# Two layers on one Trainium2 core: layer 0's swap transfers shared between SyncE and ScalarE, the attention mask in two halves, and the first layer by signs in two passes

## The chip, the core and the metric

The kernel runs on one core of a Trainium2 chip. The metric is the device time of one execution in microseconds (us), as the median of several. A span is the time from the first to the last instruction of a profiled execution. Engines: TensorE (PE; PEld is its weight load), VectorE (DVE), ScalarE (ACT), GpSimd (POOL) and SyncE (SP), which here only issues transfers. ACTq and SPq are the issues of transfers by ScalarE and by SyncE.

## The reference, cut to what matters

Layer 0 works on 32 batches of 256 tokens of 128 features. A layer norm feeds two branches that are added to the input: attention and a feed-forward part.

```python
q = (x @ Wq.T).reshape(b, s, NH, HD).transpose(0, 2, 1, 3)    # 16 heads of 64
k = (x @ Wk.T).reshape(b, s, NKV, HD).transpose(0, 2, 1, 3)   # 4 heads
q = _apply_rope(q, cos, sin); k = _apply_rope(k, cos, sin)    # x*cos + [-x2, x1]*sin
scores = einsum('bhtd,bhsd->bhts', qi, ki) * mask             # causal, decaying, no softmax
out = attention(...) @ Wo.T
# feed-forward part
alpha = mean(abs(w), axis=1); bw = alpha * sign(w)            # for w1 (512 x 128) and w2
h = gelu(x @ bw1.T + b1); out = h @ bw2.T + b2
```

The rotary embedding needs each head's two halves of 32 rows swapped. Row j of the first weight matrix is sign(w1[j]) times one number alpha[j]. A second layer follows (a convolution with gates, and a mixture of experts), which the change does not touch.

## The kernel before, in words

**Stages.** A setup block loads and prepares weights: it makes alpha, the signs and the binarised w1 and w2 (lines 209 to 229), turns them on TensorE and copies them out on ScalarE (lines 200 to 205). Then comes layer 0 (`layer0_block`), the convolution and routing, the experts, and a last stage that mixes and combines.

**Layer 0.** Each engine has its own hand-written order of work, `body(b, ...)`, for batch b; `iterations` runs it for b from -1 to B + 1, with the middle batches in a hardware loop of two bodies. Work of three batches overlaps: body b does the attention of batch b (`cur`), prepares batch b + 1 (`nxt`) and finishes batch b - 1 (`prev`; `old` is one more back). Engines wait for each other only through counting semaphores, and each engine works strictly in its own order.

**Items.** A batch has five items of 128 x 512: one of keys (k) and four quarters of queries (q0 to q3). In body b come q2 and q3 of batch b, then k, q0 and q1 of batch b + 1. Each item goes this way. TensorE projects it into bank_q (`project`, lines 486 to 488: high x high, high x low, low x high parts, so three passes stand for one exact product). ScalarE copies it to head_rows (`copy_item`, line 628), which also needs the item before the last to be joined, as there are two buffers. SyncE swaps the halves by four transfers of 32 rows (`turn`, line 387) to head_turned. VectorE multiplies head_rows by the cosines (`cosine`, line 741), and, when the four transfers have landed, head_turned by the sines, and adds (`join`, lines 748 and 751).

**Attention.** For each quarter TensorE makes the scores of two pairs j (`scores`, line 509), each into its own bank_s; VectorE multiplies each by the decay mask (`mask`, line 737); TensorE multiplies by the values (`values`, line 521); ScalarE copies out (`copy_out`, line 632). Before, scores of a quarter wait until both masks of the quarter before are done.

**Feed-forward part.** `first_layer` multiplies the normed tokens by bw1 in three passes, 12 products for the four blocks of 128 hidden rows; ScalarE applies gelu with bias (line 668); TensorE's `second_layer` (line 529) adds into bank_m0, with `heads_out` (line 534) on top.

**The end of batch b - 1 in body b.** ScalarE norms the rows (xn2, line 677) and squares them (line 684); TensorE turns xn2 (lines 606, 608) into m0; ScalarE copies x2T and the high part x2T_back_high (lines 694, 695), VectorE subtracts for the low part (line 801). One body later TensorE multiplies x2T by the gate (line 555) into the same m0, and VectorE makes logits (line 764). TensorE's second layer, which writes m0, waits for that:

```python
                if prev:
                    pe.wait_ge(gh_ready, 2 * b)
                    reach(pe, lg_ready, b - 1)
                    second_layer(0)
```

**VectorE's order around the change** (body b): moments of batch b + 1 (lines 724, 728), mask(b, 0), logits, join q1, cosine q2, low part of xnT (line 773), mask(b, 1), join q2, cosine q3, x plus result (line 783), moments, mask(b, 2), join q3, cosine k, cosine q0, join k, mask(b, 3), join q0, cosine q1, low part of x2T_back (line 801).

**ScalarE's order** (body b): copy values, copy q2, norm xn (line 646), xnT high, copy values, copy q3, copy k, copy values, copy q0, four gelus, xn2, squares, copy values, copy q1, x2T, x2T_back_high, h_rows, v_rows.

Of the kernel before, what the change touches and what calls it, by code (L numbers as in the profile page):

```python
# [25 lines left out]
P = 128  # L26
# [59 lines left out]
def layer0_loads(ctx, nc, d, w):  # L86
# [11 lines left out]
    wv = flat[0][:, at:at + NKV * HD]  # L98
    at += NKV * HD
    w["bw1T"] = flat[0][:, at:at + HID]  # L100
    w["wtap"] = flat[1][:, 0:TAPS * CH].rearrange("p (k h) -> p k h", k=TAPS)
# [27 lines left out]
def setup_block(nc, d, w):  # L129

    with ExitStack() as ctx:
# [8 lines left out]
        ta, tb = sb("sign_pos", [P, HID]), sb("sign_neg", [P, HID])  # L140
        alpha = sb("alpha", [P, HB + 1])
        bw = sb("bw_rows", [P, 2, HID])
# [49 lines left out]
        @block.scalar  # L192
        def _(act):
            act.wait_ge(s_in, 16 * len(loads))
            nc.scalar.activation(dt[:], ld[:], ACT.Exp).then_inc(s_exp, 1)
            nc.scalar.activation(s4[:, 0, :], lar[:].rearrange("p c n -> p (c n)"), ACT.Exp).then_inc(s_exp, 1)
            act.wait_ge(s_areal, 1)
            nc.scalar.activation(s4[:, 4, :], s4[:, 2, :], ACT.Exp).then_inc(s_exp, 1)
            act.wait_ge(s_sinarg, 1)
            nc.scalar.activation(s4[:, 7, :], s4[:, 5, :], ACT.Sin).then_inc(s_sin, 1)  # L200
            nc.scalar.activation(s4[:, 8, :], s4[:, 6, :], ACT.Sin).then_inc(s_sin, 1)
            act.wait_ge(s_turn, 1)
            nc.scalar.activation(w["bw1T"], pt[0][:], ACT.Copy).then_inc(s_cp, 1)
            act.wait_ge(s_turn, 2)
            nc.scalar.activation(w["bw2T"][:], pt[1][:], ACT.Copy).then_inc(s_cp, 1)

        @block.vector
        def _(dve):
# [11 lines left out]
            for m, src in ((0, w1[:].rearrange("p c d -> p (c d)")), (1, w2[:])):  # L220
                step(v.tensor_scalar(ta[:], src, 0.0, None, ALU.is_gt))
                step(v.tensor_scalar(tb[:], src, 0.0, None, ALU.is_lt))
                step(v.tensor_tensor(ta[:], ta[:], tb[:], ALU.subtract))
                for c in range(HB):
                    a = alpha[:, c:c + 1] if m == 0 else alpha[:, HB:HB + 1]
                    q = slice(c * P, (c + 1) * P)
                    step(v.scalar_tensor_tensor(tb[:, q], ta[:, q], a, src[:, q], ALU.mult, ALU.subtract))
                v.tensor_tensor(bw[:, m, :], tb[:], src, ALU.add).then_inc(s_bw, 1)
                dve.wait_ge(s_bw, m + 1)
# [53 lines left out]
def layer0_block(nc, d, w):  # L283
    with ExitStack() as ctx:
# [10 lines left out]
        wq, wqh, wql, wk, wkh, wkl, wv, wvh, wvl, wo, rope_c, rope_s, decay, b1, b2, gate, rmsw, ident, flip, rownum = w["layer0"]  # L295
        bw1h, bw1l = w["bw1h"], w["bw1l"]
        loads, s_w, s_x = w["layer0_loads"], w["s_weights"], w["s_x"]
# [77 lines left out]
        def _(sp):  # L375
# [8 lines left out]
            def turn(item, at):  # L384
                sp.wait_ge(item_copied, item + 1)
                for to, start in ((0, 32), (32, 0), (64, 96), (96, 64)):
                    sp.dma_start(rot[at][to:to + 32], raw[at][start:start + 32]).then_inc(turned[at], 16)
# [91 lines left out]
        def _(pe):  # L479
# [21 lines left out]
            def scores(b, u, par):  # L501
                n = QUARTERS * b + u
                pe.wait_ge(item_ready, q_item(b, u) + 1)
                reach(pe, mask_ready, 2 * n)
                for j in range(2):
                    for c in range(TPS):
                        for h in range(2):
# [29 lines left out]
            def first_layer(bank, half, par):  # L537
                for c in range(2):
                    rows = slice((2 * half + c) * P, (2 * half + c + 1) * P)
                    last = product(bank[:, c * S:(c + 1) * S], bw1h[:, rows], bw1l[:, rows], xnTh[par][:], xnTl[par][:])  # L540
                last.then_inc(f_done, 1)
# [79 lines left out]
        def _(act):  # L621
# [3 lines left out]
            def copy_item(item, at):  # L625
                act.wait_ge(item_done, item + 1)
                reach(act, item_ready, item - 1)
                a.activation(raw[at][:].rearrange("p j t -> p (j t)"), bank_q[:], ACT.Copy).then_inc(item_copied, 1)  # L628

            def copy_out(n, u, dst):  # L630
# [3 lines left out]
            def body(b, par, cur, prev, nxt, old):  # L634
# [28 lines left out]
                if cur:  # L663
                    for half in range(2):
                        act.wait_ge(f_done, 2 * b + half + 1)
                        for c in range(2):
                            k = 2 * half + c
                            last = a.activation(gh[:, k, :], (m1, m0)[half][:, c * S:(c + 1) * S], ACT.Gelu, bias=b1[:, k:k + 1])
                        last.then_inc(gh_ready, 1)
# [38 lines left out]
        def _(dve):  # L708
            v = nc.vector
            dve.wait_ge(s_w, 16 * len(loads))  # L710

            parts = ((wk, wkh, wkl), (wv, wvh, wvl), (wq, wqh, wql), (w["bw1T"], bw1h, bw1l))
            for whole, high, low in parts:
# [16 lines left out]

            def mask(b, u):
                n = QUARTERS * b + u
                for j in range(2):
                    dve.wait_ge(s_done, 2 * n + j + 1)
# [18 lines left out]
            def body(b, par, cur, prev, nxt, old):  # L753
# [39 lines left out]
                if cur:  # L793
                    mask(b, 3)
                if nxt:
                    join(q_item(b + 1, 0), slot_of(nb, 1), qs[0], landed(b + 1, nb, 1))
                    cosine(q_item(b + 1, 1), slot_of(nb, 2), qs[1])
                if prev:
# [724 lines left out]
def build_program(nc, d):  # L1523
    with ExitStack() as ctx:
# [14 lines left out]
        with ExitStack() as first:  # L1539
            w["bw1h"] = first.enter_context(nc.sbuf_tensor("bw1T_high", [P, HID], F32R))  # L1540
            w["bw1l"] = first.enter_context(nc.sbuf_tensor("bw1T_low", [P, HID], F32R))
            w["bw2T"] = first.enter_context(nc.sbuf_tensor("bw2T", [P, HID], F32))
# [73 lines left out]
```

## Time and profile before

| | |
|---|---|
| runs of before | 1622.38, 1624.4, 1625.57 us; median 1624.4 us |
| the profiled execution | 1623.25 us |
| its span | 1621.3 us |
| mean granted clock of TensorE | 0.982 of full |
| busy share of the span | PE 90%, PEld 79%, DVE 62%, ACT 39%, POOL 29% |

The profiled execution is 1.15 us under the median. It is read by its timelines: each row of a timeline is one instruction, or several alike merged (x4), with its start, its duration and, in brackets, how long its engine had been idle and what ended that. Instructions of one engine overlap a little, so starts are compared with starts. "issue" as the end of an idle time means that no other engine's work was seen to end it; the engine's own sequencer was busy or waited there.

### The profile page before, as it was taken

What the parts mean: (1) busy time and instruction counts of PE and PEld (TensorE: products, weight loads), DVE (VectorE), ACT (ScalarE), POOL (GpSimd) and SP (SyncE); (2) the same over time, 40 slices, a digit from 0 to 9 for tenths busy, and PEclk for the clock granted to TensorE, in tenths of its full rate; (3) what the DMA queues carried; (4) which work ended last, traced back from release to release, by engine and by line L of the source; (5) the groups of instructions that cost most, each with busy time, mean ns of one, the idle gap of its engine ahead of it and who ended that gap; (6) DMA issues with size and microseconds to landing.
All of it is one profiled execution on the core that took longest, in us unless ns stands there. A gap on an engine that the chain in (4) does not pass through costs nothing. (4 is left out here: it accounts for less than half of the span.)

```text
span 1621.3 us, 39869 instructions
## 1 busy us (share of the span) xinstructions
PE 1464.4 (90%) x12452; PEld 1282.6 (79%) x12453; DVE 1008.3 (62%) x2288; ACT 635.3 (39%) x1413; POOL 469.7 (29%) x708
## 2 busy tenths in 40 slices
PE   0699999999999999999996999766699999999898
PEld 0588888888888888888885788644599999999787
DVE  5488787887878878788783489322244444444355
ACT  1244344443444434444342223211244444444365
POOL 2112121222212222122121067672133333333332
PEclk9999999999999999999998899899799999999999
DMA  8123332323323233232332433999611111111176
GB/s 258 41 71 78 89 91 73 88 75 88 92 73 88 75 88 91 74 88 75 88 91 80 142 113 118 314 361 303 182 49 47 48 47 46 49 46 49 36 240 177
DMA packets 180979, 175.13 MB, mean 108 GB/s; under 512 B 25687, under 2 KB 155482, under 8 KB 180698
## 3 DMA queue, kind: packets, MB, share of 16 engines
q1 hardware_dynamic: 156474, 142.80, 31.0%
q0 software_dynamic: 8448, 17.58, 3.0%
q10 hardware_dynamic: 16016, 14.23, 2.8%
q8 instruction: 23, 0.38, 0.1%
q14 instruction: 18, 0.15, 0.0%
HBM read 84.45 MB, written 48.12 MB: 82 GB/s over the span
## 5 line engine op out<-in xcount | busy, mean ns | idle before, releaser
L737 DVE TENSOR_TENSOR probs<-bank_s,decay 128x768 f32<-128x768 f32 x256 | 233.0, 951 | 7.2 <-PE bank_s L509 6.5
L509 PE MATMUL bank_s<-q_roped,k_roped 64*128 64x256 f32 (+1 forms) x2048 | 204.8, 340 | 14.5 <-DVE q_roped L751 14.5
L1359 POOL DMA_INDIRECT scratch_shares<-slot_result,slot_home x136 | 130.2, 957 | 297.4 <-DVE slot_home L1335 292.5
L509 PEld LDWEIGHTS bank_s<-q_roped,k_roped 64*128 64x128 f32 x2048 | 168.8, 189 | 46.3 <-issue 21.5
L521 PE MATMUL bank_av<-probs,v_rows 128*64 128x256 f32 (+1 forms) x2048 | 195.8, 334 | 0.2 <-ACT attn_outT L632 0.2
L632 ACT ACTIVATE attn_outT<-bank_av 128x512 f32<-128x512 f32 x128 | 76.7, 599 | 253.4 <-PE bank_av L521 253.4
L521 PEld LDWEIGHTS bank_av<-probs,v_rows 128*64 128x64 f32 x2048 | 127.6, 137 | 53.2 <-issue 1.4
L1338 DVE TENSOR_TENSOR slot_rowsT_low<-bank_rowsT,slot_rowsT_high 128x128 fp32r<-128x128 f32 x136 | 39.7, 292 | 208.8 <-ACT slot_rowsT_high L1314 208.8
L1310 ACT ACTIVATE silu_a<-bank_a 128x448 f32<-128x448 f32 x136 | 74.0, 544 | 220.9 <-PE bank_g L1267 220.9
L628 ACT ACTIVATE head_rows<-bank_q 128x512 f32<-128x512 f32 x160 | 95.7, 598 | 161.3 <-PE bank_q L488 139.1
L446 POOL TENSOR_SCALAR ln_var_eps<-ln_mean_var 128x2 f32<-128x2 f32 x64 | 14.3, 223 | 483.2 <-issue 269.2
L943 POOL DMA_INDIRECT scratch_slot_in<-h_rows,slot_of_choice x128 | 127.9, 999 | 85.7 <-DVE slot_of_choice L1091 47.0
L1289 PE MATMUL bank_result<-w2T,hiddenT 112*128 x1088 | 145.8, 277 | 5.8 <-issue 5.7
L1289 PEld LDWEIGHTS bank_result<-w2T,hiddenT 112*128 112x128 f32 x1088 | 132.1, 192 | 11.2 <-issue 11.1
L534 PE MATMUL bank_m<-woT,attn_outT 128*128 128x128 f32 x1024 | 124.8, 275 | 0.0
L534 PEld LDWEIGHTS bank_m<-woT,attn_outT 128*128 128x128 f32 x1024 | 119.5, 192 | 0.0
L748 DVE TENSOR_TENSOR head_turned<-head_turned,rope_sin 128x512 f32<-128x512 f32 x160 | 109.5, 684 | 5.1 <-DMA head_turned<-head_rows 4.7
L751 DVE TENSOR_TENSOR q_roped<-q_roped,head_turned 128x512 f32<-128x512 f32 x128 | 98.8, 772 | 13.3
L741 DVE TENSOR_TENSOR q_roped<-head_rows,rope_cos 128x512 f32<-128x512 f32 x128 | 88.4, 691 | 20.9 <-ACT head_rows L628 17.0
L974 PE MATMUL bank_x<-taps_then_toeplitz,conv_in_high 128*128 128x256 f32 x256 | 79.6, 311 | 13.7 <-DMA conv_in_low<-scratch_x2T_low 13.7
L486 PE MATMUL bank_q<-xnT_high,wq_high 128*128 128x256 f32 x256 | 85.5, 334 | 1.4 <-ACT head_rows L628 1.4
L1342 DVE TENSOR_TENSOR hidden<-bank_g,silu_a 128x448 f32<-128x448 f32 x136 | 83.5, 614 | 1.5 <-ACT silu_a L1310 1.5
(267 smaller groups left out, 3277.1 us busy)
## 6 DMA issues: line engine op xcount, KB each, us to landing
head_turned<-head_rows SPq DMA_DIRECT2D x640, 64.0 KB, 2.0
toeplitz<-scratch_kpad SPq DMA_DIRECT2D x24, 1024.0 KB, 10.8
scratch_slot_in<-zero_rows SPq DMA_DIRECT2D x34, 264.0 KB, 2.8
slot_rows<-scratch_slot_in SPq DMA_DIRECT2D x136, 66.0 KB, 1.8
taps_then_toeplitz<-scratch_kpad SPq DMA_DIRECT2D x8, 1024.0 KB, 11.2
expert_shares<-scratch_shares SPq DMA_DIRECT2D x32, 256.0 KB, 4.1
x<-in_x SPq DMA_DIRECT2D x8, 512.0 KB, 7.3
scratch_x2T<-x2T SPq DMA_DIRECT2D x32, 128.0 KB, 1.8
```

Of the source, the lines that this page charges most:

```text
L486: t.matmul(out, high, other_high, start=True, stop=False)
L509: last = t.matmul(bank_s[j][:, h, c * S:c * S + S - c * P], kf[par][r, u // 2, c * P:(c + 1) * P], qs[u][r, j, c * P:S], start=True, stop= ...
L521: last = t.matmul(bank_av[h * HD:(h + 1) * HD, j * S + c * P:(j + 1) * S], vb[:, c, g * HD:(g + 1) * HD], pp[u % 2][:, j, h, c * S:c * S + ...
L534: last = t.matmul(m0[:, q], oT[at][:, k, q], wo[:, k, :], start=False, stop=(k == PAIRS - 1))
L628: a.activation(raw[at][:].rearrange("p j t -> p (j t)"), bank_q[:], ACT.Copy).then_inc(item_copied, 1)
L737: v.tensor_tensor(pp[u % 2][:, j], bank_s[j][:, :, 0:SCW], decay[:, 2 * u + j], ALU.mult).then_inc(mask_ready, 1)
L741: v.tensor_tensor(dst[:], raw[at][:], rope_c[:].unsqueeze(1).to_broadcast([P, 2, S]), ALU.mult).then_inc(cos_done, 1)
L748: v.tensor_tensor(rot[at][:], rot[at][:], rope_s[:].unsqueeze(1).to_broadcast([P, 2, S]), ALU.mult).then_inc(sin_done, 1)
L751: v.tensor_tensor(dst[:], dst[:], rot[at][:], ALU.add).then_inc(item_ready, 1)
L943: g.indirect_dma_start(d["slot_in"], bass.IndirectOffsetOnAxis(ap=slot[:, k, t:t + 1], axis=0), hrows[:, t, :], None).then_inc(sent, 16)
L1289: last = t.matmul(bank_o[par][:, 0:P], aT[par][:, k, :], w2[:, bass.ds(e, 1), k, :].rearrange("p a n -> p (a n)"), start=(k == 0), stop=(k ...
L1359: g.indirect_dma_start(d["shares"], bass.IndirectOffsetOnAxis(ap=home[at][:, 0:1], axis=0), orow[ring][:], None).then_inc(stored[ring], 16)
```

## The change

It has four parts, all in layer 0 and its setup. (1) Of the four transfers that swap an item's halves, SyncE keeps the two for rows 64 to 127; ScalarE issues the other two right behind its own copy of the item, after waiting for that copy. (2) Scores of pair j now wait for the mask of pair j of the quarter before, and not for both; VectorE's mask(b, 3) is done in two parts, with the join of q0 of the next batch between them. (3) The first layer multiplies by the signs alone, which the engine's reduced format holds exactly, so one pass with the high and one with the low part of the tokens replace three: 8 products for 12; alpha comes in as the scale of gelu. (4) The setup makes signs only for w1, alpha stays in memory for the whole of layer 0, the split of bw1 into high and low goes, and for w2 one instruction does what four did.

```diff
@@ -200,7 +198,7 @@
             nc.scalar.activation(s4[:, 7, :], s4[:, 5, :], ACT.Sin).then_inc(s_sin, 1)
             nc.scalar.activation(s4[:, 8, :], s4[:, 6, :], ACT.Sin).then_inc(s_sin, 1)
             act.wait_ge(s_turn, 1)
-            nc.scalar.activation(w["bw1T"], pt[0][:], ACT.Copy).then_inc(s_cp, 1)
+            nc.scalar.activation(w["sign1T"][:], pt[0][:], ACT.Copy).then_inc(s_cp, 1)
             act.wait_ge(s_turn, 2)
             nc.scalar.activation(w["bw2T"][:], pt[1][:], ACT.Copy).then_inc(s_cp, 1)
 
@@ -220,12 +218,12 @@
             for m, src in ((0, w1[:].rearrange("p c d -> p (c d)")), (1, w2[:])):
                 step(v.tensor_scalar(ta[:], src, 0.0, None, ALU.is_gt))
                 step(v.tensor_scalar(tb[:], src, 0.0, None, ALU.is_lt))
-                step(v.tensor_tensor(ta[:], ta[:], tb[:], ALU.subtract))
-                for c in range(HB):
-                    a = alpha[:, c:c + 1] if m == 0 else alpha[:, HB:HB + 1]
-                    q = slice(c * P, (c + 1) * P)
-                    step(v.scalar_tensor_tensor(tb[:, q], ta[:, q], a, src[:, q], ALU.mult, ALU.subtract))
-                v.tensor_tensor(bw[:, m, :], tb[:], src, ALU.add).then_inc(s_bw, 1)
+                if m == 0:
+                    v.tensor_tensor(bw[:, m, :], ta[:], tb[:], ALU.subtract).then_inc(s_bw, 1)
+                else:
+                    step(v.tensor_tensor(ta[:], ta[:], tb[:], ALU.subtract))
+                    step(v.scalar_tensor_tensor(tb[:], ta[:], alpha[:, HB:HB + 1], src, ALU.mult, ALU.subtract))
+                    v.tensor_tensor(bw[:, m, :], tb[:], src, ALU.add).then_inc(s_bw, 1)
                 dve.wait_ge(s_bw, m + 1)
 
 
@@ -293,7 +291,7 @@
 
         x1, logits = w["x1"], w["logits"]
         wq, wqh, wql, wk, wkh, wkl, wv, wvh, wvl, wo, rope_c, rope_s, decay, b1, b2, gate, rmsw, ident, flip, rownum = w["layer0"]
-        bw1h, bw1l = w["bw1h"], w["bw1l"]
+        sign1T, alpha = w["sign1T"], w["alpha"]
         loads, s_w, s_x = w["layer0_loads"], w["s_weights"], w["s_x"]
         mhalf = sb("minus_half", [P, TPS])
         zero = sb("zero_rows", [P, 4, ROW])
@@ -383,7 +381,7 @@
 
             def turn(item, at):
                 sp.wait_ge(item_copied, item + 1)
-                for to, start in ((0, 32), (32, 0), (64, 96), (96, 64)):
+                for to, start in ((64, 96), (96, 64)):
                     sp.dma_start(rot[at][to:to + 32], raw[at][start:start + 32]).then_inc(turned[at], 16)
 
             def body(b, par, cur, prev, nxt, old):
@@ -501,8 +499,8 @@
             def scores(b, u, par):
                 n = QUARTERS * b + u
                 pe.wait_ge(item_ready, q_item(b, u) + 1)
-                reach(pe, mask_ready, 2 * n)
                 for j in range(2):
+                    reach(pe, mask_ready, 2 * n - 1 + j)
                     for c in range(TPS):
                         for h in range(2):
                             r = slice(h * HD, (h + 1) * HD)
@@ -537,7 +535,9 @@
             def first_layer(bank, half, par):
                 for c in range(2):
                     rows = slice((2 * half + c) * P, (2 * half + c + 1) * P)
-                    last = product(bank[:, c * S:(c + 1) * S], bw1h[:, rows], bw1l[:, rows], xnTh[par][:], xnTl[par][:])
+                    out = bank[:, c * S:(c + 1) * S]
+                    t.matmul(out, sign1T[:, rows], xnTh[par][:], start=True, stop=False)
+                    last = t.matmul(out, sign1T[:, rows], xnTl[par][:], start=False, stop=True)
                 last.then_inc(f_done, 1)
 
             def body(b, par, cur, prev, nxt, old):
@@ -626,6 +626,9 @@
                 act.wait_ge(item_done, item + 1)
                 reach(act, item_ready, item - 1)
                 a.activation(raw[at][:].rearrange("p j t -> p (j t)"), bank_q[:], ACT.Copy).then_inc(item_copied, 1)
+                act.wait_ge(item_copied, item + 1)
+                for to, start in ((0, 32), (32, 0)):
+                    act.dma_start(rot[at][to:to + 32], raw[at][start:start + 32]).then_inc(turned[at], 16)
 
             def copy_out(n, u, dst):
                 act.wait_ge(av_done, n + 1)
@@ -665,7 +668,8 @@
                         act.wait_ge(f_done, 2 * b + half + 1)
                         for c in range(2):
                             k = 2 * half + c
-                            last = a.activation(gh[:, k, :], (m1, m0)[half][:, c * S:(c + 1) * S], ACT.Gelu, bias=b1[:, k:k + 1])
+                            last = a.activation(gh[:, k, :], (m1, m0)[half][:, c * S:(c + 1) * S], ACT.Gelu, bias=b1[:, k:k + 1],
+                                                scale=alpha[:, k:k + 1])
                         last.then_inc(gh_ready, 1)
                 if prev:
                     act.wait_ge(rs2, b)
@@ -709,7 +713,7 @@
             v = nc.vector
             dve.wait_ge(s_w, 16 * len(loads))
 
-            parts = ((wk, wkh, wkl), (wv, wvh, wvl), (wq, wqh, wql), (w["bw1T"], bw1h, bw1l))
+            parts = ((wk, wkh, wkl), (wv, wvh, wvl), (wq, wqh, wql))
             for whole, high, low in parts:
                 v.tensor_copy(high[:], whole).then_inc(s_split, 1)
             for i, (whole, high, low) in enumerate(parts):
@@ -728,9 +732,9 @@
                     last = v.bn_aggr(mv[:, n, c, :], st[:, n, c, :])
                 last.then_inc(ready, 1)
 
-            def mask(b, u):
+            def mask(b, u, pairs=(0, 1)):
                 n = QUARTERS * b + u
-                for j in range(2):
+                for j in pairs:
                     dve.wait_ge(s_done, 2 * n + j + 1)
                     if j == 0:
                         reach(dve, av_done, n - 1)
@@ -791,9 +795,12 @@
 
                     join(k_item(b + 1), slot_of(nb, 0), kf[nb], landed(b + 1, nb, 0))
                 if cur:
-                    mask(b, 3)
+                    mask(b, 3, pairs=(0,))
                 if nxt:
                     join(q_item(b + 1, 0), slot_of(nb, 1), qs[0], landed(b + 1, nb, 1))
+                if cur:
+                    mask(b, 3, pairs=(1,))
+                if nxt:
                     cosine(q_item(b + 1, 1), slot_of(nb, 2), qs[1])
                 if prev:
                     dve.wait_ge(backh_ready, b)
@@ -1537,8 +1544,8 @@
              "conv_b": sb("conv_b_row", [2, CH]), "pick": sb("pick_half", [2, 2])}
         w["x2T_all"] = w["h_rows"][:].rearrange("p t e -> p (t e)")[:, 0:B * S].rearrange("p (b t) -> p b t", b=B)
         with ExitStack() as first:
-            w["bw1h"] = first.enter_context(nc.sbuf_tensor("bw1T_high", [P, HID], F32R))
-            w["bw1l"] = first.enter_context(nc.sbuf_tensor("bw1T_low", [P, HID], F32R))
+            w["sign1T"] = first.enter_context(nc.sbuf_tensor("sign1T", [P, HID], F32R))
+            w["alpha"] = first.enter_context(nc.sbuf_tensor("alpha", [P, HB + 1], F32))
             w["bw2T"] = first.enter_context(nc.sbuf_tensor("bw2T", [P, HID], F32))
             layer0_loads(first, nc, d, w)
             setup_block(nc, d, w)
```

Before this, the diff only takes bw1T out of the loaded weights and puts alpha into memory that lives as long as layer 0.

## Rows read from the trace of the kernel before

**Rows 1.** The loop: one line's instructions (count, ns each, first and last start).
```profile
L783 DVEq FUSED_REGOPS  x28: 69/69/69, 148.6 to 833.6; - x28
```

**Rows 2.** Busy time in 500 to 600 us: PE, PEld, DVE, ACT, POOL, then clock.
```profile
500.00:600.00 100.00, 98.55 (x924) 85.31 (x922) 79.35 (x144) 44.46 (x108) 21.59 (x48) 1.00 0.32 84
```

**Rows 3.** Timeline of TensorE, one iteration: start us, us, engine, line [idle before].
```profile
508.27 0.19 PEld L486 LDWEIGHTS bank_m<-xnT_high,bw1T_high 128*128 128x128 f32 x1
...
509.57 0.19 PEld L488 LDWEIGHTS bank_m<-xnT_high,bw1T_low 128*128 128x128 f32 x1
...
513.66 0.27 PE L606 MATMUL bank_m<-ident,xn 128*128 128x128 f32 x1
...
515.30 1.58 PE L509 MATMUL bank_s<-q_roped,k_roped 64*128 64x256 f32 x16 [0.34 <-DVE q_roped L751]
...
518.26 0.61 PE L555 MATMUL bank_m<-gateT,x2T 128*128 128x8 f32 x4
...
519.62 0.57 PE L529 MATMUL bank_m<-bw2T,gelu_h 128*128 128x128 f32 x3
```

**Rows 4.** Timeline of ScalarE, the same iteration.
```profile
508.89 0.60 ACT L628 ACTIVATE head_rows<-bank_q 128x512 f32<-128x512 f32 x1 [0.60 <-DVE q_roped L751]
...
509.38 1.56 ACT L668 ACTIVATE gelu_h<-bank_m,b_cols 128x256 f32<-128x256 f32 x4
...
510.81 0.90 ACT L677 ACTIVATE xn<-x,ln_shift,ln_rstd 128x128 f32 x2
...
512.25 0.19 ACT L684 ACTIVATION_READ_ACCUMULATOR squares<-xn 128x1 f32 x1
...
512.97 0.60 ACT L632 ACTIVATE attn_outT<-bank_av 128x512 f32<-128x512 f32 x1 [0.53 <-PE bank_av L521]
...
513.86 0.60 ACT L628 ACTIVATE head_rows<-bank_q 128x512 f32<-128x512 f32 x1 [0.30 <-PE bank_q L488]
...
514.74 0.38 ACT L695 ACTIVATE x2T_back_high<-bank_m 128x256 fp32r<-128x256 f32 x1
```

**Rows 5.** Timeline of VectorE, the same iteration.
```profile
511.52 1.81 DVE L737 TENSOR_TENSOR probs<-bank_s,decay 128x768 f32<-128x768 f32 x2
...
515.70 0.41 DVE L801 TENSOR_TENSOR x2T_back_low<-bank_m,x2T_back_high 128x256 fp32r<-128x256 f32 x1
...
516.85 1.82 DVE L737 TENSOR_TENSOR probs<-bank_s,decay 128x768 f32<-128x768 f32 x2
...
519.11 0.37 DVE L764 TENSOR_SCALAR logits<-bank_m,ln_rstd 128x8 f32 x2 [0.43 <-PE bank_m L555]
```

**Rows 6.** The swap transfers of line 387: ns of one issue (min/median/max), and us to landing.
```profile
L387 SPq DMA_DIRECT2D head_turned<-head_rows x640: 507/591/1981, 51.5 to 858.3; - x160
...
DMA to landing us min/median/max: 1.9/2.0/3.7
```

**Rows 7.** Timeline of the last stage: ScalarE issues two transfers, then its next instruction.
```profile
1557.80 1.20 ACTq L1481 DMA_DIRECT2D out_x<-x_rows  x2
...
1559.05 1.09 ACT L1469 ACTIVATE y_turns<-conv_out 128x512 f32<-128x512 f32 x1 [1.28 <-issue]
```

**Rows 8.** ScalarE's own issues elsewhere in the kernel: ns min/median/max of one.
```profile
L1481 ACTq DMA_DIRECT2D out_x<-x_rows x64: 546/615/941, 1548.3 to 1618.9; - x64
...
L1298 ACTq DMA_DIRECT2D w2T<-in_w2T x1: 384/384/384, 1132.6 to 1132.6; - x1
```

**Rows 9.** Timeline of the last stage: issues of SyncE and ScalarE side by side.
```profile
1605.46 0.46 SPq L1417 DMA_DIRECT2D expert_shares<-scratch_shares  x1
...
1605.50 0.55 ACTq L1481 DMA_DIRECT2D out_x<-x_rows  x1
...
1562.88 0.86 ACTq L1481 DMA_DIRECT2D out_x<-x_rows  x1
```

**Rows 10.** Groups by line, 100 to 840 us: ScalarE without and with a scale per row.
```profile
L684 ACT ACTIVATE squares<-xn 128x128 f32<-128x128 f32 x58 | 17.5, 302 | 0.9
...
L698 ACT ACTIVATE h_rows<-xn,ln_rstd 128x128 f32 (+1 forms) x58 | 20.2, 406 | 0.0
```

More of the change, by code:

```diff
@@ L98, in layer0_loads @@
     wv = flat[0][:, at:at + NKV * HD]
-    at += NKV * HD
-    w["bw1T"] = flat[0][:, at:at + HID]
     w["wtap"] = flat[1][:, 0:TAPS * CH].rearrange("p (k h) -> p k h", k=TAPS)
@@ L140, in setup_block @@
         ta, tb = sb("sign_pos", [P, HID]), sb("sign_neg", [P, HID])
-        alpha = sb("alpha", [P, HB + 1])
+        alpha = w["alpha"]
         bw = sb("bw_rows", [P, 2, HID])
```

## The prediction

> **What bounds the kernel now.** I read the page's slices first: layer 0 fills about 50 to 880 us and is one loop. Its period comes from one instruction that is issued once per loop body: 28 of them between 148.6 and 833.6 us, so 685.0 / 27 = 25.37 us a batch [rows 1]. In a stretch of that loop TensorE is busy 98.6% of the time, VectorE 79%, ScalarE 44%, at a granted clock of 1.00 [rows 2]. So TensorE bounds the loop, and ScalarE looks half idle. That share is an average. I therefore took the timelines of the three engines over one batch, and there the slack is uneven. In the second half of a batch (508 to 519 us) ScalarE runs almost without a break: copy of q0, four gelus, the two norms, the squares, a copy of values, copy of q1, x2T and x2T_back_high; its only waits are 0.53 and 0.30 us, both for TensorE [rows 4]. VectorE then takes x2T_back_high and subtracts (515.70), does the moments, the mask of the next batch's first scores (516.85 to 518.67), waits 0.43 us for TensorE's gate product, and makes the logits (519.11 to 519.48) [rows 5]. TensorE's second layer overwrites that bank, so it waits for lg_ready and starts at 519.62 [rows 3]; its weight load comes at 519.59. This is the chain I price: ScalarE, then VectorE, then TensorE, with little slack in it.
>
> **The change part by part.** All of it is against the profiled execution, 1623.25 us (span 1621.3); the median of the runs is 1624.4, 1.15 more.
>
> First layer: 12 products become 8. The first and the twelfth weight load are 508.27 and 509.57 [rows 3], 1.30 / 11 = 0.118 us apart, so four fewer are 0.47 us of TensorE a batch. It is on TensorE's path.
>
> Mask split and finer wait: the q0 join goes ahead of the second half of mask(b, 3). The pair of masks ran 511.52 to 513.33 [rows 5], so the join can start 0.9 us sooner, and TensorE's 0.34 us wait for q_roped ahead of the scores at 515.30 [rows 3] goes. What is queued behind: the second mask half, done near 514.7, before values needs it at 516.8. Cost nothing. Together TensorE could save 0.81 us a batch, if nothing else became late.
>
> Half of the swap transfers go to ScalarE. SyncE's issue takes 0.51 to 0.59 us and lands 2.0 us later [rows 6]; two instead of four in a row bring the last landing forward by 1.2 us. In the steady loop the q0 landing was hidden up to 513.3 and is now wanted at 512.4; two issues from 509.51 give 510.0 + 2.0 = 512.1, in time. The price stands on ScalarE. Each copy is now followed by a wait for the copy itself and two issues, with everything else of ScalarE queued behind. The nearest rows are ScalarE's own issues in the last stage: two took 1.20 us, and its next instruction started 0.05 us after their end, having idled 1.28 us for nothing else [rows 7]. So an issue holds the engine. Median and minimum of one are 0.615 and 0.546 us, the cheapest elsewhere 0.384 us [rows 8]; the pair is bounded by 0.77 below and, if SyncE's two go first each time, by 2.40 above. I take 1.20, the row of the same kind and count. A gain from it is excluded, since ScalarE issued nothing here before.
>
> Of the five pairs a batch, those after q3 and k fall into idle time of ScalarE of over 2 us, and that after q2 ahead of the first norm ends before TensorE, itself late, wants it. Those after q0 and q1 are on the chain.
>
> Gelu with a scale per row: with a scale from memory an activation of 128 x 128 takes 406 ns, without 302 [rows 10]. I take 0.1 us for each of four, bounds 0 and 0.2.
>
> Now the walk, in the times of this batch. Copy of q0 ends at 509.49 as before (it waits for VectorE's q3 join, which has not moved). Issues until 510.71, gelu from 510.76 instead of 509.38: 1.38 late [rows 4]. With 0.4 of gelu the squares end at 512.44 + 1.78 = 514.22 instead of 512.44, the slack of 0.53 and 0.30 is used up, and the copies follow at 514.22 and 0.49 later at 514.71; q1's copy ends at 515.31. Issues from 515.33 to 516.53, x2T at 516.58, x2T_back_high 0.28 later at 516.86, done 517.24 instead of 515.12. VectorE's subtraction starts at 517.26 instead of 515.70, 1.56 late. Moments and mask move with it, the mask ends at 520.23, the logits at 520.57, and TensorE starts the second layer 0.11 later as before: 520.68 against 519.59. That is **1.09 us later a batch**; TensorE's own 0.81 is inside it, spent on waiting. From the second layer on, TensorE leads again as it did, so the loop closes at 25.37 + 1.09 = 26.46 us.
>
> The whole: the gate product exists from batch 2 to 31, 30 batches: 30 x 1.09 = 32.7. Against it, the first items wait for landings, which come 1.2 us sooner (about 1.5 us on the path before the first scores), batch 0 saves 0.81, and the last first layer 0.47: together 2.8. The setup's fewer VectorE steps end under SyncE's loads and GpSimd's taps: nothing. After layer 0 nothing changes. 1624.4 + 32.7 - 2.8 = **1654 us**.
>
> **A rule weighed.** SyncE and ScalarE now start on the same signal. Beside each other they took 0.46 and 0.55 us, neither longer than alone, though one second issue took 0.86 instead of about 0.62 [rows 9]. So I count the issues as parallel. The Trainium skill (Perfetto Trace Analysis, section on the HWDGE DMA instruction) says that an issuing sequencer first locks the one descriptor generator for exclusive use. Taken whole, that makes the four issues follow one another; the rows agree with it only now and then. The rival below gives what it would cost.
>
> **The rivals.**
> Issues that exclude each other: the pair on ScalarE costs between 1.44 (0.24 more, as once in rows 9) and 2.40. The walk has two pairs in it, so a full exclusion adds 2 x 1.20 = 2.4 a batch: 30 x 3.49 = 105 and 1726 us; half of it gives 1690. For it: both engines wait for one semaphore, every time. Against: most neighbouring issues in the last stage were not stretched.
> ScalarE's issue costs the engine nothing (it comes from the sequencer while the copies run): then the chain stays where it was and VectorE's 0.43 us wait is what can be cashed, up to TensorE's 0.81: 31 x 0.44 = 14 plus 1.5 for the head gives 1609, at most 31 x 0.81 + 1.5 = 27, 1598. **Faster.** It decides from a price per pair under about 0.65 us with the gelu cost, 0.85 without (1.09 less 0.4, halved, under 1.20). For it: no row shows ScalarE issuing in this loop, and as a share of time it has room. Against: the idle 1.28 us of rows 7.
> A middle price: the cheapest issue of rows 8, a pair for 0.77. 1.09 - 2 x 0.43 = 0.23 a batch, 1629; without the gelu cost -0.17, 1616. Near no change.
> That the change doesn't do what it says, the landing being no earlier: then q0 is joined at 513.3 and scores start near 515; ScalarE's chain ends later still, so 1654 stands.
>
> **How the numbers follow.** Own case: 0.65, from pair 1.13 and gelu 0 (1.09 - 0.14 - 0.4 = 0.55, 1638) to pair 1.44 and gelu 0.2 (1.09 + 0.48 + 0.4 = 1.97, 1681). Exclusion 0.13 (1681 to 1726), middle 0.10 (1616 to 1629), free issue 0.12 (1598 to 1610). A measurement of this kernel tells 0.2%, 3.2 us, from no change. Faster: 0.12 + 0.03 of the middle = 0.15; the same 0.05; slower 0.65 + 0.13 + 0.02 = 0.80. The range takes the own case, the middle above 1622 and exclusion up to 1695: **1622 to 1695**, leaving out 0.12, 0.03 and about 0.05.
>
> **What would show it.** Right: in the loop, ACTq issues of 1.1 to 1.3 us after each copy; gelu starting 1.3 us after the end of q0's copy; VectorE waiting over 1 us for x2T_back_high; TensorE idle by over 1.5 us before the second layer (released by the logits) and by some 0.3 us before the transposes of xn2 (511.71 + 1.78 = 513.49 against 513.66 - 0.47); TensorE's share in the loop near 93% ((0.986 x 25.37 - 0.47) / 26.46); a period near 26.5 us; gelu near 0.58 us. Wrong: a period under 25.4, gelu following q0's copy at once, or no wait ahead of the second layer; or pairs of issues over 1.5 us, for exclusion. If the wait is there but elsewhere (ahead of scores, or for xn), the mechanism is right and the walk is not.

## The result and the profile after

The changed kernel takes 1678.14 us as the median of 4 runs (1676.15 to 1682.75), the kernel before 1624.54: the ratio is 1.034, with a 95% interval of 1.0317 to 1.0362. It is 53.6 us slower. The forecast was 1654 us in a range of 1622 to 1695. One kernel below, q1_four, ran in a faster state (two runs near 1742 us) and a slower one (two near 1775), and only the faster runs are compared.

The profiled execution has a span of 1674.1 us, 52.8 more. This row is VectorE's addition of x and result, one a batch (count, ns, first and last start):

```profile
L787 DVE TENSOR_TENSOR x<-bank_m,x x32: 424/425/426, 94.3 to 927.7; 128x256 f32 x28, 128x256 f32<-128x256 f32 x4
```

And this one the busy time from 500 to 600 us (PE, PEld, DVE, ACT, POOL, then clock), which answers to [rows 2]:

```profile
500.00:600.00 100.00, 92.62 (x850) 79.25 (x850) 73.07 (x129) 42.11 (x100) 19.77 (x43) 0.98 0.27 73
```

Before, the 32 additions ran from 98.0 to 875.1 us. The first now comes 3.7 us earlier and the last 52.6 us later, and what follows layer 0 takes as long as before. So the whole loss is in the loop, and there TensorE's share fell from 98.6% to 92.6%.

ScalarE's timeline over one batch answers to [rows 4]:

```profile
535.71 0.60 ACT L628 ACTIVATE head_rows<-bank_q 128x512 f32<-128x512 f32 x1 [0.60 <-DVE q_roped L755]
...
536.34 1.41 ACTq L631 DMA_DIRECT2D head_turned<-head_rows  x2
...
537.87 1.93 ACT L671 ACTIVATE gelu_h<-bank_m,b_cols,alpha 128x256 f32<-128x256 f32 x4 [1.56 <-issue]
...
539.68 0.88 ACT L681 ACTIVATE xn<-x,ln_shift,ln_rstd 128x128 f32 x2
...
541.20 0.58 ACT L635 ACTIVATE attn_outT<-bank_av 128x512 f32<-128x512 f32 x1
...
541.67 0.58 ACT L628 ACTIVATE head_rows<-bank_q 128x512 f32<-128x512 f32 x1
...
542.29 1.41 ACTq L631 DMA_DIRECT2D head_turned<-head_rows  x2
...
543.89 0.38 ACT L698 ACTIVATE x2T<-bank_m 128x256 f32<-128x256 f32 x1 [1.64 <-issue]
...
544.17 0.38 ACT L699 ACTIVATE x2T_back_high<-bank_m 128x256 fp32r<-128x256 f32 x1
```

Gelu starts 2.16 us after the start of q0's copy (it was 509.38 - 508.89 = 0.49): the two issues held the engine, and "issue" stands as what ended its idle time. x2T_back_high starts 2.50 us after the start of q1's copy (it was 0.88). VectorE behind it, as in [rows 5]:

```profile
544.68 0.42 DVE L808 TENSOR_TENSOR x2T_back_low<-bank_m,x2T_back_high 128x256 fp32r<-128x256 f32 x1 [1.70 <-ACT x2T_back_high L699]
...
545.85 1.82 DVE L741 TENSOR_TENSOR probs<-bank_s,decay 128x768 f32<-128x768 f32 x2
...
547.59 0.35 DVE L768 TENSOR_SCALAR logits<-bank_m,ln_rstd 128x8 f32 x2
```

It waits 1.70 us for x2T_back_high, and the logits end 0.35 us after 547.59. TensorE, as in [rows 3]:

```profile
540.69 0.32 PE L606 MATMUL bank_m<-ident,xn 128*128 128x128 f32 x1 [0.51 <-ACT xn L681]
...
541.97 1.58 PE L507 MATMUL bank_s<-q_roped,k_roped 64*128 64x256 f32 x16
...
548.09 1.13 PE L527 MATMUL bank_m<-bw2T,gelu_h 128*128 128x128 f32 x8 [1.51 <-DVE logits L768]
```

TensorE waits 0.51 us for the norm xn2. The 0.34 us wait for q_roped ahead of the scores (541.97) is gone, as intended. Then comes 1.51 us of waiting for the logits, after which the second layer starts: 548.09 - 535.71 = 12.38 us after the start of q0's copy, against 519.62 - 508.89 = 10.73 before. The loop's two bodies differ a little: in the other one the wait for the logits is 1.9 us and that for xn2 0.43 us.

### The profile page after: what moved, and what is told of

Its sections match the earlier page's. It is cut to its first block and busy times, and to the rows that moved or that the text cites. A ratio compares the mean times of both kernels' runs of the same rounds, so it can differ in the third digit from the quotient of the medians.

```text
span 1674.1 us, 39603 instructions
## 1 busy us (share of the span) xinstructions
PE 1462.4 (87%) x12324; PEld 1273.1 (76%) x12325; DVE 1003.0 (60%) x2278; ACT 644.8 (39%) x1413; POOL 470.7 (28%) x708
## 5 line engine op out<-in xcount | busy, mean ns | idle before, releaser
L532 PEld LDWEIGHTS bank_m<-woT,attn_outT 128*128 128x128 f32 x1024 | 123.0, 197 | 0.0
L752 DVE TENSOR_TENSOR head_turned<-head_turned,rope_sin 128x512 f32<-128x512 f32 x160 | 118.6, 741 | 3.7 <-DMA head_turned<-head_rows 3.6
L527 PE MATMUL bank_m<-bw2T,gelu_h 128*128 128x128 f32 x512 | 74.3, 292 | 50.0 <-DVE logits L768 50.0
L527 PEld LDWEIGHTS bank_m<-bw2T,gelu_h 128*128 128x128 f32 x512 | 66.3, 202 | 55.3 <-issue 55.3
L755 DVE TENSOR_TENSOR q_roped<-q_roped,head_turned 128x512 f32<-128x512 f32 x128 | 88.6, 692 | 13.4
```

The costliest lines, as they stand in the source:

```text
L527: t.matmul(m0[:, q], gh[:, k, q], w["bw2T"][:, k * P:(k + 1) * P], start=(k == 0), stop=False)
L532: last = t.matmul(m0[:, q], oT[at][:, k, q], wo[:, k, :], start=False, stop=(k == PAIRS - 1))
L752: v.tensor_tensor(rot[at][:], rot[at][:], rope_s[:].unsqueeze(1).to_broadcast([P, 2, S]), ALU.mult).then_inc(sin_done, 1)
L755: v.tensor_tensor(dst[:], dst[:], rot[at][:], ALU.add).then_inc(item_ready, 1)
```

## The experiments

Times are medians, each with the ratio to the kernel before from the runs beside it. "Batch" is the mean distance of VectorE's additions of x and result (as in the first row above, taken one by one), from the seventh to the 28th distance, over batches in which the granted clock did not fall. The two bodies of the loop alternate (26.98 and 27.13 us in the changed kernel), and the mean takes both.

| kernel | us | ratio (95%) | batch, us |
|---|---|---|---|
| before | 1624.5 | 1 | 25.35 |
| changed | 1678.1 | 1.034 (1.0317 to 1.0362) | 27.04 |
| sp_all | 1634.3 | 1.0076 (1.0059 to 1.0092) | 25.67 |
| act_only | 1679.3 | 1.035 (1.0333 to 1.0367) | 26.71 |
| act_three | 1645.6 | 1.0138 (1.0121 to 1.0155) | 26.08 |
| no_scale | 1678.6 | 1.0349 (1.0331 to 1.0366) | 26.68 |
| signs_only | 1624.0 | 0.9999 (0.9988 to 1.0009) | 25.34 |
| masks_only | 1634.0 | 1.0065 (1.0048 to 1.0081) | 25.67 |
| act_q0 | 1618.9 | 0.9966 (0.9952 to 0.998) | 25.34 |
| act_q1 | 1635.3 | 1.0071 (1.005 to 1.0092) | 25.71 |
| q0_one | 1601.5 | 0.9862 (0.9846 to 0.9879) | 24.69 |
| masks_q0 | 1611.0 | 0.9923 (0.9907 to 0.994) | 25.01 |
| act_only_fill | 1663.6 | 1.0246 (1.0229 to 1.0264) | 26.71 |
| q1_four | 1742.1 (two runs) | none | 28.10 |

**sp_all: the issues back to SyncE.**

```diff
-                for to, start in ((64, 96), (96, 64)):
+                for to, start in ((0, 32), (32, 0), (64, 96), (96, 64)):
                     sp.dma_start(rot[at][to:to + 32], raw[at][start:start + 32]).then_inc(turned[at], 16)
...
-                act.wait_ge(item_copied, item + 1)
-                for to, start in ((0, 32), (32, 0)):
-                    act.dma_start(rot[at][to:to + 32], raw[at][start:start + 32]).then_inc(turned[at], 16)
```

> The changed kernel with all four swap transfers issued by SyncE again; mask order, finer waits and signs stay. Theory (ScalarE's issues sit on the chain from q0's copy to x2T_back_high, the mask and the logits): that chain goes back, 1.6 us a batch of TensorE's wait for the logits goes. But q0's last landing is again near 3.8 us after its copy, so the join that now comes between the two mask halves waits some 0.9 us, and with it the rest of VectorE's order: 1605 to 1630 us. Rival (the loss comes from the signs and the scale of gelu, or from the new mask order itself): it stays above 1655 us.

1634.3 us: 43.8 us of the 53.6 go with ScalarE's issues. It is 4 us above the expected range and still slower than before; the rival (over 1655 us) is out. VectorE and TensorE in this kernel:

```profile
519.65 0.69 DVE L749 TENSOR_TENSOR head_turned<-head_turned,rope_sin 128x512 f32<-128x512 f32 x1 [0.86 <-DMA head_turned<-head_rows]
...
521.63 0.70 PE L507 MATMUL bank_s<-q_roped,k_roped 64*128 64x256 f32 x4 [0.83 <-DVE q_roped L752]
```

VectorE stands 0.86 us before q0's join for the last landing, with the second mask half behind it, and TensorE waits 0.83 us for q_roped instead of 0.34 [rows 3]. So with the late landing the split mask should make things worse by itself; masks_only, below, tests that.

**act_only: that part alone.** The kernel before with the second half of the diff above reversed (SyncE two, ScalarE two).

> The kernel before with only the swap transfers shared between SyncE and ScalarE. Theory: each pair holds ScalarE for 1.5 to 1.6 us, two pairs are on the chain, the slack of 0.83 us is used up first and gelu costs nothing more: 1.5 to 1.9 us a batch, 1667 to 1680 us. Rival (the masks and signs carry part of the loss): 1635 to 1655 us.

1679.3 us, as slow as the changed kernel. Its batch at full clock is shorter (26.71 us), yet the total is the same; what makes up the difference is in the clock, below. The time fell into the expected range with the clock's help: the batch is 26.71 - 25.35 = 1.36 us longer, and not 1.5 to 1.9.

**act_three: only the pairs off the chain.** `copy_item` and `turn` take a flag, so that ScalarE issues only for q2, q3 and k.

> The changed kernel, but ScalarE issues its half only for q2, q3 and k; for q0 and q1 SyncE issues all four. Theory: these three pairs fall into idle time of ScalarE, so the time is that of the kernel with all on SyncE, within 10 us (q2's may cost up to 0.3 us a batch through the norm behind it). Rival (any issue on ScalarE costs, wherever it stands): 3/5 of the difference remains, over 1645 us.

1645.6 us, 11.3 more than sp_all. By its own bounds this misses the theory (within 10 us) and just touches the rival's (over 1645), but the rival's mechanism, 3/5 of the 43.8 us, would be 26. Three of the five pairs of a batch cost 11.3 us and adding the other two 32.5 (some 7 of it through the clock, below), so place matters more than number. The three are not free: the batch is 0.4 us longer than in sp_all, and in every second batch of this kernel TensorE waits 0.41 us for the norm that stands behind q2's pair. In the changed kernel no such wait shows.

**no_scale: what the scale costs.**

```diff
-                                                scale=alpha[:, k:k + 1])
```

> The changed kernel without the scale in gelu; the factor alpha of the first layer's rows is left out of the computation. Theory: gelu is on the chain and the scale costs 0.1 us for each of four, 0.4 us a batch over 30 batches: 12 us less than the changed kernel, 1666 us. Rival (the scale is free, or gelu has slack): no difference, 1678 us.

This kernel leaves the factor alpha out, so its results are not those of the layer; only its times are used. By the time the theory failed: no gain. By the trace it did not. Two additions of this kernel in successive batches, from its timeline; then its gelu (ns min/median/max); then the changed kernel's gelu and, from the same view, ScalarE's issues of line 631:

```profile
531.42 0.42 DVE L786 TENSOR_TENSOR x<-bank_m,x 128x256 f32 x1 [1.40 <-PE bank_m L532]
...
558.04 0.43 DVE L786 TENSOR_TENSOR x<-bank_m,x 128x256 f32 x1 [1.48 <-PE bank_m L532]
```

```profile
L671 ACT ACTIVATE gelu_h<-bank_m,b_cols x128: 466/475/488, 78.0 to 916.1; 128x256 f32<-128x256 f32 x128
```

```profile
L671 ACT ACTIVATE gelu_h<-bank_m,b_cols,alpha x128: 554/563/574, 78.1 to 916.0; 128x256 f32<-128x256 f32 x128
...
L631 ACTq DMA_DIRECT2D head_turned<-head_rows x320: 514/602/2341, 50.7 to 909.6; - x160
```

A batch of this body of the loop takes 26.62 us where the changed kernel takes 26.98, 0.36 less, and gelu 475 ns instead of 563. So the scale is on the chain with nearly the price I gave it. The 11 us it should have brought are taken back, in other batches. Three additions of the changed kernel show how:

```profile
530.94 0.42 DVE L787 TENSOR_TENSOR x<-bank_m,x 128x256 f32 x1 [1.40 <-PE bank_m L532]
...
557.92 0.42 DVE L787 TENSOR_TENSOR x<-bank_m,x 128x256 f32 x1 [1.48 <-PE bank_m L532]
...
586.51 0.42 DVE L787 TENSOR_TENSOR x<-bank_m,x 128x256 f32 x1 [1.40 <-PE bank_m L532]
```

The batch from 530.94 takes 26.98 us and the next 28.59, where 27.13 is usual in that body. The busy times and the granted clock inside that slower batch (0.66), and again from 580 us on (1.00):

```profile
574.00:579.00 5.00, 3.77 (x21) 3.81 (x22) 3.29 (x6) 0.91 (x3) 1.36 (x3) 0.66 0.43 133
...
580.00:600.00 20.00, 19.47 (x190) 16.45 (x190) 14.78 (x24) 8.11 (x20) 3.40 (x7) 1.00 0.20 50
```

The fall stands behind TensorE's wait for the logits. The second layer's eight products take 1.13 us at the full clock and 2.04 us here, after a wait that was just as long in an earlier batch without a fall:

```profile
521.11 1.13 PE L527 MATMUL bank_m<-bw2T,gelu_h 128*128 128x128 f32 x8 [1.91 <-DVE logits L768]
...
575.23 2.04 PE L527 MATMUL bank_m<-bw2T,gelu_h 128*128 128x128 f32 x8 [1.90 <-DVE logits L768]
```

From 575 to 578 us the granted clock is 0.50, the lower of the two levels (1.2 GHz of 2.4). Cut into 28 stretches of 27 us from 100 us on, the loop shows a mean clock below 1.00 in 5 for the changed kernel, 11 for act_only and 12 for no_scale, and in none for before. A batch with a fall takes 1.4 to 1.6 us more than the same body without.

**act_only_fill: is it TensorE's idle time that makes the clock fall?** In act_only, 12 products go ahead of the wait for the logits; their result is not used.

```diff
+                if old and cur:
+                    pe.wait_ge(ot_ready, n)
+                    for i in range(12):
+                        t.matmul(bank_av[:, 0:S], bw1h[:, (i % 4) * P:(i % 4 + 1) * P], xnTh[par][:], start=True, stop=True)
                 if prev:
                     pe.wait_ge(gh_ready, 2 * b)
```

> The kernel act_only (before, with the swap transfers shared), with 12 more products of 256 columns ahead of TensorE's wait for the logits, into a bank that is free there; their result is not used. Theory (TensorE's idle time in that wait makes its granted clock fall for a stretch in 10 of 31 batches, 1.6 us each): the batch at full clock stays 26.6 us, the falls go or become rare, 1660 to 1668 us. Rival (the falls have another cause): they stay, 1676 us or more.

Busy times and clock from 600 to 700 us, act_only first, then with the products:

```profile
600.00:700.00 100.00, 93.20 (x859) 80.69 (x860) 72.93 (x133) 39.29 (x95) 20.48 (x46) 0.98 0.28 79
```

```profile
600.00:700.00 100.00, 98.96 (x930) 85.59 (x926) 75.55 (x134) 41.88 (x104) 19.79 (x43) 1.00 0.27 75
```

TensorE's busy share goes from 93.2% to 99.0% by useless work, the clock from 0.98 to 1.00, no stretch falls, the batch at full clock stays (26.71), and the kernel gains 15.7 us. TensorE's wait for the logits is down to 0.39 us in every second batch, and none shows in the others. So it is shown that the idle time in this wait makes the clock fall; why it does so in some batches and not in others is not.

**signs_only: the signs in two passes, alone.** sp_all with the mask order and the waits of before.

> The kernel before with only the signs in two passes (alpha as gelu's scale); mask order, waits and SyncE's four issues as before. Theory: TensorE is freed of 0.47 us a batch, gelu's 0.36 us more fits into ScalarE's slack of 0.83 us, and what can be cashed is VectorE's 0.43 us wait ahead of the logits: 24.9 to 25.0 us a batch, 1608 to 1614 us. Rival (gelu's scale eats it): no change, 1620 to 1626 us.

1624.0 us, no change, and the expectation missed. TensorE's scores and ScalarE's gelu:

```profile
514.15 1.14 PE L507 MATMUL bank_s<-q_roped,k_roped 64*128 64x256 f32 x10 [0.81 <-DVE q_roped L752]
...
508.22 1.93 ACT L668 ACTIVATE gelu_h<-bank_m,b_cols,alpha 128x256 f32<-128x256 f32 x4
```

TensorE's 0.47 us turned into its wait for q_roped: 0.81 instead of 0.34. VectorE's order fixes when q0 is joined (both masks first), and scores, values, the gate product and the logits follow from that; a shorter first layer did not move it. VectorE's 0.43 us wait for the gate product stayed.

**masks_only: the split mask, alone.** The second half of the diff in `scores`, `mask` and VectorE's body, on the kernel before.

> The kernel before with only the mask in two halves around q0's join, and the finer wait. Theory: VectorE now meets the landing of q0 0.9 us early and waits for it, as in the run with all on SyncE (0.86 us a batch), and everything behind it is later: 25.6 to 25.9 us a batch, 1630 to 1640 us. Rival (TensorE's wait for q_roped goes, as my prediction had it): 1608 to 1616 us.

1634.0 us, as expected: without an earlier landing the new order waits for the landing.

**act_q0 and act_q1: one of the two pairs on the chain.**

> The changed kernel, but ScalarE issues its half only for q0; SyncE issues all four for the others. Theory: the landing is early enough for the split mask, and the single pair on the chain (1.56 us with 0.36 us of gelu, less 0.83 us of slack) makes x2T_back_high some 0.9 us late, which VectorE's wait for it just about absorbs: 25.1 to 25.5 us a batch, 1612 to 1625 us. Rival (half of the changed kernel's loss remains with half of the pairs): near 1650 us.

> The changed kernel, but ScalarE issues its half only for q1. Theory: q0's landing is late as with all on SyncE, VectorE is late by that already, and q1's pair makes x2T_back_high no later than that: 25.7 us a batch as with all on SyncE, 1632 to 1640 us. Rival (the pairs add up): near 1660 us.

Both came out as the theory had it, and the rivals (near 1650 and near 1660 us) are out: 1618.9 and 1635.3 us. The pairs do not add up. By the rows, ScalarE's slack and VectorE's take in the delay of q0's pair, and in act_q1 VectorE waits for q0's late landing anyway. With both pairs (and those of q2, q3 and k) the batch is 27.04 - 25.34 = 1.70 us longer than with q0's alone, near the 1.64 us that ScalarE idles for one pair: the first fits into the slack and the second is paid in full. The kernel with these two pairs and no others was not run. In act_q0 ScalarE and VectorE meet, x2T_back_high ending at 511.04 and VectorE taking it at 511.17 without a wait:

```profile
510.65 0.39 ACT L701 ACTIVATE x2T_back_high<-bank_m 128x256 fp32r<-128x256 f32 x1
...
511.17 0.42 DVE L810 TENSOR_TENSOR x2T_back_low<-bank_m,x2T_back_high 128x256 fp32r<-128x256 f32 x1
```

**q0_one: the smallest dose.** ScalarE issues one transfer, for q0 only; SyncE three.

```diff
-                for to, start in ((0, 32), (32, 0)):
+                for to, start in ((0, 32),):
                     act.dma_start(rot[at][to:to + 32], raw[at][start:start + 32]).then_inc(turned[at], 16)
```

> As act_q0, but ScalarE issues only one of q0's four transfers and SyncE three. Theory: one issue holds ScalarE 0.7 us instead of 1.56, within its slack, and the last landing is only 0.6 us later than with two: 24.8 to 25.1 us a batch, 1602 to 1614 us. Rival (the later landing costs what the issue gives back): 1616 to 1622 us, as act_q0.

1601.5 us, 1.4% faster than before and the best of all. Its additions:

```profile
L789 DVE TENSOR_TENSOR x<-bank_m,x x32: 424/425/426, 94.9 to 855.5; 128x256 f32 x28, 128x256 f32<-128x256 f32 x4
```

Compared with sp_all, the last landing comes 0.6 us earlier (VectorE's wait for it ahead of q0's join is 0.23 us instead of 0.86), and ScalarE is held for one issue only (514 ns at least, as line 631 above has it). The batch is 0.66 us shorter than before. How much of this the split mask brings and how much the two passes, no run separates for this dose; one early issue without either was not run.

**masks_q0: are the signs worth it?** act_q0 with the first layer in three passes and no scale.

> The kernel before with the mask in two halves and ScalarE's two issues for q0 alone; the first layer in three passes, gelu without a scale. Theory: act_q0 is held by ScalarE's chain, which is 0.36 us shorter without the scale: 24.9 to 25.1 us a batch, 1606 to 1613 us. Rival (TensorE's 0.47 us more are on the path): 1617 to 1625 us.

1611.0 us, 7.9 less than act_q0, or 0.4% by the two ratios; the batch is 0.33 us shorter. Where ScalarE is the bound, 0.36 us of gelu cost more than 0.47 us of TensorE bring.

**q1_four: doubling the cost, with nothing beside it.** In the changed kernel ScalarE issues all four for q1, SyncE none.

> The changed kernel, but for q1 ScalarE issues all four transfers and SyncE none, so nothing is issued beside it. Theory (an issue takes 0.55 to 0.62 us on ScalarE, and only the second one beside SyncE's takes 0.88): four take 2.3 to 2.4 us, x2T follows 2.5 us after the copy of q1, and the batch at full clock takes 26.97 + 0.95 = 27.9 us; 1702 to 1712 us. Rival (an issue takes 0.7 us on ScalarE, whatever SyncE does): four take 2.8 us, 28.4 us a batch, over 1717 us.

The four issues and the activation behind them:

```profile
511.55 2.44 ACTq L630 DMA_DIRECT2D head_turned<-head_rows  x4
...
514.18 0.38 ACT L697 ACTIVATE x2T<-bank_m 128x256 f32<-128x256 f32 x1 [2.67 <-issue]
```

Four in 2.44 us, 0.61 each: without SyncE beside it an issue is not stretched. In the changed kernel, the second issues after q1's copy stand side by side, and the pair after q2's copy overlaps SyncE's by half:

```profile
515.61 0.59 SPq L385 DMA_DIRECT2D head_turned<-head_rows  x1
...
515.61 0.88 ACTq L631 DMA_DIRECT2D head_turned<-head_rows  x1
...
519.94 1.16 ACTq L631 DMA_DIRECT2D head_turned<-head_rows  x2
...
520.52 1.17 SPq L385 DMA_DIRECT2D head_turned<-head_rows  x2
```

0.88 us beside SyncE's, which loses nothing, and 1.16 for the pair when SyncE comes 0.58 us later. The rival (2.8 us for four) is out. The batch at full clock took 28.10 us where 27.9 was expected, but the whole took 1740.2 and 1744.0 us in its two faster runs and not 1702 to 1712, for the clock fell in two thirds of the profiled batches. The expectation left the clock out.

## Why the prediction was right, and where not

**The chain: shown.** Issues on ScalarE, gelu, copies, x2T_back_high, VectorE's mask, the logits, the second layer: each wait stands in the trace where the walk had it. sp_all removes it, act_only has it alone, and with only one of the two pairs the kernel is as slow as sp_all (act_q1) or no slower than before (act_q0). The 0.3 us before the transposes of xn2 measured 0.51; TensorE's share of 93% measured 92.6%; the wait for q_roped is gone.

**Mis-sized: the pair of issues.** The walk took 1.20 us and 0.05 behind it; the issues took 1.41 and ScalarE's idle time was 1.56 to 1.64. Both pairs are on the chain, 0.29 + 0.35 = 0.64 us a batch over the walk, of which 0.58 shows in the batch (27.04 - 26.46). The step that failed is "So I count the issues as parallel". The stretch of 0.24 us that [rows 9] had once is the usual case where both engines start on one signal; only q2's pair, which SyncE joins 0.58 us late, keeps to 1.16. The rival of full exclusion (2.40) is out too, for the pair took 0.25 us more and not 1.20. The Trainium skill (Perfetto Trace Analysis, the section on the HWDGE DMA instruction) has the sequencer lock the descriptor generator for exclusive use. The rows agree with it at most for these 0.25 us; that the lock is their cause is not shown.

**Missing: the clock.** No term of the sum was for it. With some 2 us of idle time a batch on TensorE (0.51 + 1.51 in the rows above) the granted clock fell in 5 batches of the loop, 5 x 1.4 = 7 us. The range and the own case (up to 1681 us) hold 1678 by their width; the walk's own sum had nothing for these 7 us.

**The sum by what was measured:** 30 x 1.69 = 51 for the batch, 7 for the clock, less 3.7 for the head (2.8 was forecast for it, batch 0 and the last first layer together): 54, against 53.6. I had 30 x 1.09 - 2.8 = 30.

**Gelu's scale: right**, 0.35 to 0.37 us a batch for 0.4. **The pair after q2: right here**, since no wait for its norm shows in the changed kernel, but act_three shows that it costs where the rest does not cover it. **TensorE's saving: right in size, wrong as a reserve.** The 0.47 us are real, but signs_only shows that nothing of it can be cashed by itself; the rival "free issue" counted on them as a gain. **The mask split: right only with its cover.** That it costs nothing rests on the early landing (512.1 in the prediction); sp_all and masks_only show 0.3 us a batch of loss without it.

## What to carry to other kernels

Price a transfer issue on a computing engine like an instruction of that engine, with the wait for the data ahead of it, and look at what stands behind it in that engine's order; here the kernel with one such issue a batch was 1.4% faster than before, and the one with ten (two for each of five items) 3.4% slower. Parts that were meant to help each other should be tried in the smallest working combination: masks alone lost, signs alone gave nothing, masks with q0's early pair gained 0.8%, and masks and signs with one early transfer 1.4%. And when a change lengthens the waits of a busy TensorE, look at the granted clock as a cost of its own.

## What the runs showed of the hardware

The unexpected one is that clock. In a loop at 1.00 throughout, the granted clock began to fall now and then once TensorE waited about 2 us a batch, more often in no_scale and act_only (12 and 11 stretches of 28) than in the changed kernel (5), although their batches were shorter; in act_only, useless products in the gap removed it all. Equal totals of three kernels (1678.1, 1679.3, 1678.6) hid batches of 27.04, 26.71 and 26.68 us. Why the falls come more often in those two than in the changed kernel stays open. Of two issues on ScalarE beside two on SyncE the second took 0.88 us instead of 0.61, while SyncE's kept its 0.59; the pair took 1.41 us, against 1.16 when SyncE started 0.58 us later.
